# Loading three quarters of the mixer's Toeplitz matrices, with the zero quarter cleared once

## What was changed

The rows of the lower 64 partitions (p < 64) are loaded for columns 64 to 127 only, in a transfer of 512 rows of 256 bytes; the upper 64 partitions are loaded whole, in a second transfer of 512 rows of 512 bytes. Before it was one transfer of 1024 rows of 512 bytes. GpSimd clears the zero quarter of each of the eight ring slots once, with the waits that the first loads have; TensorE waits for the clearing of a slot at its first use. The matmuls are the same.

```diff
@@ own_tile, TensorE
-                    pe.wait_ge(s_toep[g % TRING], 16 * (g // TRING + 1))
+                    pe.wait_ge(s_toep[g % TRING], 32 * (g // TRING + 1))
+                    if g < TRING:
+                        pe.wait_ge(s_tz, g + 1)
@@ mixer_pool, GpSimd
             pool.sem_inc(s_g1, 1)
+            for g in range(TRING):
+                pool.wait_ge(s_u, 2 * (g - g % 2) + 4)
+                pool.memset(toep[g][0:WIN, :, 0:WIN], 0.0).then_inc(s_tz, 1)
@@ mixer_sync, SyncE
-                src = bass.AP(tensor=kpad.tensor, offset=kpad.offset + g * GC * 2 * P, ap=[[1, P], [2 * P, GC], [1, P]])
-                sp.dma_start(toep[g % TRING], src).then_inc(s_toep[g % TRING], 16)
+                at = kpad.offset + g * GC * 2 * P + WIN
+                src = bass.AP(tensor=kpad.tensor, offset=at, ap=[[1, WIN], [2 * P, GC], [1, WIN]])
+                sp.dma_start(toep[g % TRING][0:WIN, :, WIN:P], src).then_inc(s_toep[g % TRING], 16)
+                src = bass.AP(tensor=kpad.tensor, offset=at, ap=[[1, WIN], [2 * P, GC], [1, P]])
+                sp.dma_start(toep[g % TRING][WIN:P, :, :], src).then_inc(s_toep[g % TRING], 16)
```

More of the change, by code:

```diff
@@ L285, in build @@
         s_toep = [sem(f"s_toep{i}") for i in range(TRING)]
+        s_tz = sem("s_tz")
         s_ipk = sem("s_ipk")
```

## What the kernel has to compute

```python
xz = einsum('bld,ed->bel', hidden_states, in_proj_w);  x, z = split(xz, 2)
x = silu(conv1d(x, conv_w) + conv_b)                    # 4 taps, depthwise
K = 2.0 * real(einsum('hn,hnl->hl', C * dB, exp(dtA[:, :, None] * ell)))
y = irfft(rfft(x, n=2L) * rfft(K, n=2L))[..., :L] + D_skip * x     # 256 channels, L = 1024
out = einsum('bel,de->bld', y * silu(z), out_proj_w)
```

## Baseline

| | before |
|---|---|
| median of 3 runs | 989.72 us |
| lowest and highest | 982.99 and 994.65 us |
| the profiled execution: its time | 983.0 us |
| the profiled execution: its span | 981.2 us |
| TensorE busy | 869.9 us (89%) |
| VectorE, ScalarE, GpSimd busy | 653.3, 587.4, 579.8 us |
| transfers from `kpad` | 32 of 512 KB, median 7.2 us from issue to landing |
| all DMA packets | 55114, 57.32 MB |

### Its profile

One profiled execution on the slowest core, in us unless ns is written; L12 is line 12 of the kernel. 1 busy time (PEld: TensorE's weight loads), 2 busy tenths in 40 slices (PEclk: granted clock), 3 DMA queues, 4 the chain that ended last, 5 costly groups with the idle time before them and its releaser, 6 DMA issues. The chain is left out here.

```text
span 981.2 us, 21337 instructions
## 1 busy us (share of the span) xinstructions
PE 869.9 (89%) x8064; PEld 573.9 (58%) x8064; DVE 653.3 (67%) x1198; ACT 587.4 (60%) x1739; POOL 579.8 (59%) x262
## 2 busy tenths in 40 slices
PE   4899999999999985899686877899999999999876
PEld 2576665666666663456664754566666665666652
DVE  3787697787878762498295135776867686686631
ACT  1478777877778772423310113787777777867741
POOL 4988675857667630289930006887667675856600
PEclk9899999999999998779797897999999999999997
DMA  5234211110211010000069931121211111110101
GB/s 189 51 98 141 66 40 28 44 44 23 48 30 34 23 33 12 0 1 1 12 182 284 240 132 33 45 55 23 49 28 45 33 44 32 35 34 23 45 1 53
DMA packets 55114, 57.32 MB, mean 58 GB/s; under 512 B 4667, under 2 KB 40037, under 8 KB 54757
## 3 DMA queue, kind: packets, MB, share of 16 engines
q1 hardware_dynamic: 55012, 55.96, 21.6%
HBM read 27.37 MB, written 3.41 MB: 31 GB/s over the span
## 5 line engine op out<-in xcount | busy, mean ns | idle before, releaser
L872 POOL TENSOR_TENSOR arena<-arena 128x1024 f32<-128x1024 f32 x64 | 151.2, 2362 | 159.3 <-DVE arena L747 158.4
L879 POOL TENSOR_TENSOR rn<-smax,exp_half 128x16 f32<-128x16 f32 x64 | 187.4, 2928 | 16.2 <-DVE smax L786 12.9
L690 ACT ACTIVATE arena<-bank,mx 128x128 f32<-128x128 f32 x512 | 181.0, 400 | 1.8 <-DVE mx L756 1.7
L655 ACT ACTIVATE arena<-bank 128x512 f32<-128x512 f32 x128 | 77.0, 602 | 152.2 <-DVE arena L747 152.0
L354 POOL TENSOR_TENSOR rstd<-vare,exp_half 128x4 f32<-128x4 f32 x28 | 29.5, 1052 | 189.4 <-DVE vare L348 189.4
L887 POOL TENSOR_TENSOR arena<-arena,rn 128x1024 f32<-128x1024 f32 x64 | 125.7, 1963 | 5.0
L690 ACT ACTIVATION_READ_ACCUMULATOR arena<-bank,mx 128x1 f32 x512 | 123.1, 240 | 0.0
L768 DVE TENSOR_TENSOR arena<-arena,rsum 128x512 f32<-128x512 f32 x128 | 98.2, 808 | 2.2
L574 PE MATMUL bank<-arena,w 128*128 128x512 f32 (+1 forms) x192 | 93.4, 626 | 4.1 <-ACT arena L679 2.5
L756 DVE TENSOR_REDUCE mx<-bank 128x4 f32<-128x512 f32 x128 | 82.1, 682 | 20.3 <-PE bank L471 18.8
L745 DVE TENSOR_TENSOR arena<-bank,arena 128x512 f32<-128x512 f32 x128 | 87.3, 682 | 10.0 <-PE bank L415 8.8
(11 more groups left out here) (163 smaller groups left out, 1771.6 us busy)
## 6 DMA issues: line engine op xcount, KB each, us to landing
vmix<-v SPq DMA_DIRECT2D x128, 128.0 KB, 2.4
arena<-kpad SPq DMA_DIRECT2D x32, 512.0 KB, 7.2
arena<-xa SPq DMA_DIRECT2D x32, 128.0 KB, 2.4
arena<-xb SPq DMA_DIRECT2D x32, 128.0 KB, 2.3
arena<-in_wqkv SPq DMA_DIRECT2D x4, 768.0 KB, 7.3
rotd<-arena SPq DMA_DIRECT2D x1, 2048.0 KB, 8.6
arena<-rotd SPq DMA_DIRECT2D x1, 2048.0 KB, 7.7
x_main<-in_x SPq DMA_DIRECT2D x4, 256.0 KB, 3.9
```

The lines of the kernel that those rows point to most:

```text
L655: act.activation(sq[t % 2][:, at:at + INNER], bk[:, :], ACT.Square).then_inc(s_to, 1)
L690: last = act.activation(prob[:, r, j, :], SC[r][:, j * P:(j + 1) * P], ACT.Exp, bias=mx[:, 4 * r + j:4 * r + j + 1], accum_out=esum[:, t % ...
L872: pool.tensor_tensor(t1[t % 2], t1[t % 2], t2[t % 2], ALU.add).then_inc(s_add, 1)
L879: pool.tensor_tensor(rn[:, :], smax[:, t % 2, :], exp_half[:, :], ALU.pow).then_inc(s_rn, 1)
```

## Forecast, written ahead of the run

The prediction took the DMA engines to limit the Toeplitz stage, with TensorE waiting for loads. It weighed a saving of about 7 us equally against a 1 to 3 us loss, summing to 3 us off: 987 us, between 978 and 1003 us.

## Timing with the edit

Slower: a run takes 0.65% more time than it did.

| | before | after |
|---|---|---|
| median of 20 runs each | 988.0 us | 994.13 us |
| lowest and highest | 982.99, 995.49 us | 990.56, 998.82 us |
| ratio after to before | | 1.0065, 95% interval 1.0043 to 1.0087 |
| the profiled execution's span | 981.2 us | 990.7 us |

The kernel became slower by about 6 us, though a quarter of the bytes of these loads was gone. The first view is the DMA summary of the kernel after for 515 to 560 us, as the earlier trace rows of before.

What follows compares the result with a forecast made beforehand.

Steps and rivals of the forecast that it cites:

- What bounds the stage: Toeplitz stage, about 511 to 561 us: TensorE waits 12.3 us before matmuls for loads; DMA engines are the limit, 104.6% filled.
- The price of a short packet: Toeplitz loads: a 256-byte packet takes about 21 ns against 30.7 for 512 bytes, saving 0.3 us a group, about 7 us.
- The other case: Toeplitz loads: packet price doesn't fall below 512 bytes, so no gain and 1 to 3 us lost; held about equally likely.
- the price of the cut: Toeplitz loads: 32 more transfers with their own completion cost an estimated 1 to 3 us, if short packets save nothing.
- The rival on the slower side: Toeplitz loads: short packet costs twice a 512-byte one, group near 2.9 us, kernel near 1013 us; slower by over 1%: 0.18.
- The clearings: GpSimd, before the stage's first matmul: the eight clearings fall in its idle time, at no cost worth a term.

Runs made afterwards that it cites:

- the upper half alone: Kernel before, but one transfer a group loads only the upper 64 partitions, 512 rows of 512 bytes; lower ones keep old data: 978.96 us, ratio 0.99.

## Review

### Why the prediction was wrong

The prediction was 987 us, a gain of some 3 us, within 1% either way; the kernel went the other way, from 988.0 to 994.13 us (ratio 1.0065, interval 1.0043 to 1.0087). The size is within the range that was given; the direction is not the one that was forecast.

**Main cause.** The change loads the matrices of each group of 8 channels in two transfers, each to 64 neighbouring partitions, and such a transfer runs at about two thirds of the rate (178 and 199 GB/s beside 286); this takes back more than the missing quarter of the bytes saves. With the load of the kernel before cut into the same two halves and nothing left out, the kernel took 1009.73 us beside 990.44 us, a group every 2.65 us instead of 1.83. With the same number of transfers, packets and bytes, but cut by channels or into even and odd partitions, so that each transfer reaches over the whole range of 128 partitions, it took 990.2 and 990.11 us beside 988.91 us. The Trainium skill's page "SBUF — State Buffer", section "Door 1: The DMA port swizzle", states the rule: partitions 0 to 63 lie behind eight of the sixteen ports through which DMA writes, and 64 to 127 behind the other eight. By its table of ports the even partitions alone lie behind all sixteen, and so do the odd ones. The runs agree with it (199 and 178 GB/s by halves, 287 GB/s for even and odd), but the ports themselves are in no trace here. What is read from HBM moves with the partitions that are written, and no run changed one alone; a single transfer that reads as narrow a stretch of the taps, with rows of 256 bytes to all partitions, was not slow (18.8 ns a packet).

**What bounds the stage** was read rightly: TensorE waits for the loads (12.3 us before, 18.1 us after), and the DMA engines are full (a share of 104.6% before, 119.8% after).

**The price of a short packet** was also near. It was estimated at 21 ns, with the rate of the kernel's first loads as the price of the bytes; one transfer a group of 256-byte rows to 128 partitions took 18.8 ns a packet, against 28.4 ns for 512 bytes. The Trainium skill's page "DMA: Bandwidth & Descriptors", in its specifications, names 512 bytes as the least for full rate, with a read-modify-write below. The rate does fall with 256-byte rows, from 286 to 215 GB/s, but the 512-byte rows are not at full rate either (393 GB/s at the start of the kernel, with rows of 3.4 KB on average), and the read-modify-write is in no trace here. The other case, no saving at all, had been given an equal chance, so only half of the saving was in the forecast; with all of it the forecast would have been some 3 us further off.

**The step that failed** is the price of the cut. The prediction said that the 32 more transfers, with their own completion, cost an estimated 1 to 3 us, and that only where short packets save nothing; no row of the kernel before showed that price. For a second transfer as such it is about right: cut by channels, the kernel was 1.3 us slower between the medians (ratio 1.002, interval 0.9992 to 1.0049). For the cut that was made it is not: by halves of the partitions, with all the bytes, it was 19.3 us. The prediction took every packet at the price of a transfer to 128 partitions, whatever partitions it writes, and so put this loss at nothing. In the halves a 512-byte packet takes 40 ns with both halves in turn and 46 ns with the upper half alone.

**The sum as it should have been**, from the traces of the stage (first load issued to last weight load): the cut into halves lengthens it from 71.7 to 92.5 us, by 20.8 us; leaving out the zero quarter brings it back to 76.4 us, by 16.1 us; the net is 4.7 us. By the pace it is 0.82 us a group lost and 0.63 us regained (1.83, 2.65 and 2.02 us a group). The medians say the same within their spread: 19.3 us lost, and 6.1 us in the end. The regained part is larger than the 0.3 us a group that was predicted, since in the halves the time goes with the bytes: 384 KB in 2.02 us and 512 KB in 2.65 us are 195 and 198 GB/s. At the prices of transfers over all 128 partitions a group would need 32 x 18.8 + 32 x 28.4 ns = 1.51 us and save 0.32 us, as predicted; that is worked out, and no kernel here ran it.

That the measured time lies within 1% is partly luck: a loss of 20.8 us in the stage, which the prediction didn't have, met a saving of 16.1 us, where the prediction had reckoned with 7 at most.

**The rival on the slower side** was that a short packet costs twice a long one, with a group every 2.9 us and the kernel at 1013 us. It had the right direction and the wrong mechanism: a group came every 2.02 us, and what grew was the price of packets to one half of the partitions, from 28.4 to 40 and 46 ns at 512 bytes.

**The clearings** of the zero quarter on GpSimd were taken as free. The trace shows them in GpSimd's idle time, the last over 1.2 us before TensorE's first use, and without them the stage is as long (76.9 us beside 76.4) and TensorE's waits for the loads are the same (18.6 us beside 18.1). The timing is less clear: without them the kernel took 992.56 us beside 990.44 us, 2.1 us slower than before instead of 6.1. So up to 4 us, or somewhat more, of the measured loss could be theirs by time alone. The profiled executions vary by more than that outside the stage, whatever the kernel, and this stays open.

### What to carry to other kernels

Before a transfer is cut or trimmed, ask which partitions each piece writes, and not only how many bytes and packets it has: where DMA sets the pace, pieces that keep the whole range of 128 partitions cost little, and pieces on one half of it each can lose more than the missing bytes save (20.8 us lost and 16.1 us saved here). A region of zeros that lies in a block of 64 partitions by 64 columns is an unhappy shape for this; leaving out columns for all partitions is the cheap direction (974.63 us beside 990.44 us with half the columns left out, though then the product lacks what they held). An arrangement with the partitions interleaved, so that the short rows lie on every other partition, wasn't tried here.

### What the runs showed of the hardware

- The rate of loads from HBM to SBUF by what a transfer covers, rows of 512 bytes, with the queue full: 286 GB/s to 128 partitions, 287 to the even and the odd ones in turn, 268 cut by channels, 199 to the lower and upper half in turn, 178 to the upper half alone.
- The upper half of the range alone takes well over half of the rate of the whole range at this row size (178 of 286 GB/s). Rows of 512 bytes don't reach the highest rate of this kernel: its first loads, with rows of 3.4 KB on average, ran at 393 GB/s between 4.5 and 9 us. The rows of the Toeplitz loads also overlap and start 4 bytes apart, and no run separates that from their length.
- The DMA share, with the queue full, was 104 to 111% with transfers over all partitions and 117 to 120% with transfers to halves, for fewer packets in the same time: each packet was open longer. Here a share that rose while the packets fell went with the slower transfers.
- With the loads out of the way another wait comes close behind: with only columns 64 to 127 loaded, in one transfer a group, the kernel took 974.63 us, and TensorE waited 2.3 us for the loads and 5.7 us for VectorE (1.4 us before).
